# Second attention: the small units between pairs of heads stand at other slots, two together at three of them

## The chip, the cores and the metric

The kernel runs on one core of a Trainium2 chip. A core has TensorE (PE, matmuls and transposes), VectorE (DVE), ScalarE (ACT), GpSimd (POOL) and SyncE (SP, which here only issues DMAs); each works through its own instructions in order and waits for the others by semaphores. The metric is device time in microseconds for one execution, the median of several runs.

## What is computed

Two layers of a small model: 8 sequences of 112 tokens with 256 features, attending to a context of 375 tokens of 128 features. Each layer is a cross attention and a mixture of experts, both on the normalised input and added to it.

```python
x = x + xattn0(layernorm(x), ctx)      # one head
x = x + ffn0(layernorm(x))             # 8 experts, top 2, Sinkhorn routing
x = x + xattn1(layernorm(x), ctx)      # 16 heads of 16 features, with output matrix Wo
x = x + ffn1(layernorm(x))             # 8 experts, top 2, softmax routing

def xattn1(q, k, v):                   # q: [8, 112, 256]
    qh, kh, vh = heads(q @ Wq + bq), heads(k @ Wk + bk), heads(v @ Wv + bv)
    attn = softmax(einsum('bhqd,bhkd->bhqk', qh, kh) / 4)
    return concat(einsum('bhqk,bhkd->bhqd', attn, vh)) @ Wo + bo
```

The change is in the code of `xattn1` alone.

## The kernel before

The program has four stages in a row: first attention, first experts, second attention (here from about 384 us on), second experts. A "batch" is one of the 8 sequences.

**The second attention** is a software pipeline over batches b = 0 to 9 and, in each, over 16 heads h = 0 to 15. While batch b gets its exponentials and its product with the values, batch b + 1 already gets its scores and their maxima. All engines run loops over the same slots (b, h), and the order on each engine is written out by hand.

Per head TensorE does `scores(b + 1, h)` (L892, one matmul of 112 x 375, into one of 3 banks of PSUM) and `shifted(b, h)` (L903, three matmuls that give the transposed scores less the maximum, into one of 2 banks); they stand in pairs of heads. VectorE does `maximum(b + 1, h)` (L1521), which frees the score's bank: score n waits for maximum n − 3. ScalarE does `exponent(b, h)` (L1138), which frees the bank of `shifted`: head n waits for exponential n − 2. At every fourth head TensorE does `values` (L918, 24 small matmuls), the product with the values for a quad of heads.

**The units** are the small steps that each batch needs once or twice. Each is one piece of TensorE work in bank 6 or 7 in turn, and a copy or sum by another engine that empties the bank. Before TensorE does a unit, it waits until the unit two places before it in the order (the one with the same bank) has been emptied (`taken`). The units, with TensorE's line and the engine that empties:
- `xnT1`, `xnT2` (L841): transposes of the normalised x, for the queries and for the router; ScalarE (L1116).
- `q` (L846): the queries; VectorE adds the bias (L1492), then GpSimd makes two half-precision parts of them (L484, L486).
- `place0`, `place1` (L854): the two parts laid out per head, heads 0 to 7 and 8 to 15; ScalarE (L1124). Needs GpSimd's parts.
- `shift0`, `shift1` (L861): the maxima, transposed, for heads 0 to 7 and 8 to 15; VectorE subtracts them from the queries (L1499). Needs the maxima of its half.
- `avT` (L865): the attention's output transposed; VectorE divides by the sums (L1503, L1504).
- `cat` (L869): the result transposed again; ScalarE (L1129). Needs `avT`'s division.
- `wo` (L874): product with Wo; VectorE adds the bias and x (L1508, L1511).
- `logits` (L878): the router's product; VectorE copies (L1513).

The table `UNITS` (L78) gives for slot h the unit and the distance from b to the batch it is for. TensorE does the units of slots h and h + 1 behind the pair of heads h, h + 1 (and behind `values`, where there is one). VectorE and ScalarE do their part of a unit of slot h at h + 1, behind the maximum and the exponential there. `UNIT_ORDER` lists all units in that order, and `UNIT_AT` is a unit's place in it, from which its bank and its semaphore follow. `BEFORE` lists the units done ahead of the pipeline.

VectorE has further steps at fixed slots: `combine` (two sums, L1443 and L1445) at 0, `spread(b + 2, 0, part)` (statistics, L1462 to L1469) at 1 to 3, `normal(b + 2, 0)` (L1478) at 4, `spread(b − 1, 1, part)` at 11 to 13 and `normal(b − 1, 1)` at 15. Between `spread` and `normal` GpSimd takes the root (L475), in its own order behind the parts of the queries. SyncE issues the loads of keys (L339) and values (L346) for later batches when TensorE is done with their buffers.

Below, the start of a batch is TensorE's first score of it in the loop over b.

Of the kernel before, what the change touches and what calls it, by code (L numbers as in the profile page):

```python
# [14 lines left out]
B, T, D = 8, 112, 256  # L15
# [36 lines left out]
class Chain:  # L52
# [19 lines left out]
    def now(self):  # L72
# [2 lines left out]

UNITS = {0: ("xnT2", -2), 2: ("shift1", 0), 3: ("logits", -2), 4: ("avT", -1), 5: ("xnT1", 2), 7: ("cat", -1),  # L78
         8: ("q", 2), 9: ("wo", -1), 10: ("shift0", 1), 12: ("place0", 2), 14: ("place1", 2)}

BEFORE = {-1: (("xnT1", 0), ("q", 0), ("place0", 0), ("place1", 0)), 7: (("xnT1", 1), ("shift0", 0), ("q", 1)),
          11: (("place0", 1), ("place1", 1))}


def unit_order():

    for h in sorted(BEFORE):
        yield from BEFORE[h]
    for b in range(B + 2):
        for h in range(HEADS):  # L90
            if h in UNITS and 0 <= b + UNITS[h][1] < B:
                name, of = UNITS[h][0], b + UNITS[h][1]
                if (name, of) not in sum(BEFORE.values(), ()):
                    yield name, of


UNIT_ORDER = list(unit_order())
UNIT_AT = {unit: at for at, unit in enumerate(UNIT_ORDER)}


def unit_here(b, h):

    if h not in UNITS:
        return None
    name, of = UNITS[h][0], b + UNITS[h][1]
    if not 0 <= of < B or (name, of) in sum(BEFORE.values(), ()):
        return None
    return name, of


def build(nc, a):
    ctx = ExitStack()
    with ctx:
# [431 lines left out]
        def _(pe):  # L545
# [384 lines left out]
            for b in range(B + 2):  # L930
                for h in range(0, HEADS, 2):

                    for k in range(2):
                        if b + 1 < B:
                            scores(b + 1, h + 1 - k)
                        if b < B:
                            shifted(b, h + k)
                    if h % HP == 0:
                        if b < B and h:
                            values(b, h // HP - 1)  # L940
                        elif not h and 0 < b <= B:
                            values(b - 1, QUADS - 1)
                    for k in range(2):
                        if unit_here(b, h + k):
                            unit(*unit_here(b, h + k))
            routing(1)
            experts(1)

# [2 lines left out]
        def _(act):  # L951
# [200 lines left out]
            for b in range(B + 2):  # L1152
                for h in range(HEADS):
                    if b < B:
                        exponent(b, h)
                    if h == 2 and 0 < b <= B:
                        av_out(b - 1)
                    if h and unit_here(b, h - 1):
                        unit(*unit_here(b, h - 1))
            routing(1)  # L1160
            experts(1)

# [2 lines left out]
        def _(dve):  # L1165
# [373 lines left out]
            for b in range(B + 2):  # L1539
                for h in range(HEADS):  # L1540
                    if b + 1 < B:
                        maximum(b + 1, h ^ 1)
                    if h == 0 and b + 2 < B:
                        combine(0, b + 2)
                    if h in (1, 2, 3) and b + 2 < B:
                        spread(b + 2, 0, h - 1)
                    if h == 4 and b + 2 < B:
                        normal(b + 2, 0)
                    if h and unit_here(b, h - 1):
                        unit(*unit_here(b, h - 1))  # L1550
                    if h in (11, 12, 13) and 0 <= b - 1 < B:
                        spread(b - 1, 1, h - 11)
                    if h == 15 and 0 <= b - 1 < B:
                        normal(b - 1, 1)
            dve.wait_ge(S("la_ready"), 2 * B)
            routing(1)
# [74 lines left out]
```

## Time and profile before

| | |
|---|---|
| Median of 3 runs | 671.74 us (670.93 to 672.79) |
| The profiled execution's own time | 666.86 us |
| Its span, first to last instruction | 665.1 us |
| TensorE busy | 542.5 us, 82% |
| VectorE busy | 421.1 us, 63% |
| ScalarE busy | 316.5 us, 48% |
| Second attention, batches 1 to 5 | 15.10 us each, save the first of them |
| Mean granted TensorE clock | 0.84 of full |

The profile is of one execution. A timeline row is a run of instructions of one line: when it started, how long it was busy, engine, line, operation, what it writes and reads, how many; in brackets the idle time of the engine ahead of it and who ended that. A windows row gives a stretch and its length, then busy time and number of instructions of TensorE's matmuls, its weight loads, VectorE, ScalarE and GpSimd in this order, then the granted clock of TensorE (1.00 is full), the DMA share and GB/s.

### The profile page before, as it was taken

The numbers are of one execution on the slowest core, as the hardware profiler recorded it, in microseconds if no ns is written. First come the engines' busy times: TensorE is split into PE (matmuls) and PEld (weight loads), VectorE is DVE, ScalarE is ACT, GpSimd is POOL, SyncE is SP. The second block draws the span as 40 slices with busy tenths as digits, with TensorE's granted clock in tenths as the row PEclk, the third lists the DMA queues.
The fourth block names the chain that finished last, engine by engine and source line by source line (L and its number), as shares of the span: only waits on it lengthen the run. The fifth ranks groups of instructions, "written<-read, shape, count | busy, mean of one in ns | idle before, by whom it ended". The sixth has DMA issues, their size and how long they took to land.

```text
span 665.1 us, 13163 instructions
## 1 busy us (share of the span) xinstructions
PE 542.5 (82%) x3993; PEld 369.6 (56%) x3993; DVE 421.1 (63%) x1168; ACT 316.5 (48%) x751; POOL 125.6 (19%) x155
## 2 busy tenths in 40 slices
PE   6777568876299999999999479999898629999990
PEld 5655444443166666666666347676676326665660
DVE  3565545555067768878788556888885256774454
ACT  1444335445068755455555214565555207883220
POOL 4010020000560000000056510111110027202440
PEclk9767755559589999999999855999997759999995
DMA  8643334355764444535356381333342035620116
GB/s 239 207 142 118 141 110 138 133 160 182 252 156 151 143 134 126 170 97 150 137 180 217 111 219 70 93 95 96 112 132 75 16 127 148 189 96 26 64 65 181
DMA packets 35933, 89.77 MB, mean 135 GB/s; under 512 B 4584, under 2 KB 23472, under 8 KB 35840
## 3 DMA queue, kind: packets, MB, share of 16 engines
q1 hardware_dynamic: 31840, 77.94, 37.2%
q0 software_dynamic: 4032, 11.02, 5.7%
q8 instruction: 38, 0.62, 0.4%
q14 instruction: 23, 0.19, 0.1%
HBM read 68.10 MB, written 22.38 MB: 136 GB/s over the span
## 4 chain that ended last, share of the span: by engine, by line
PE 61%; DVE 20%; issue 6%; DMA 5%; ACT 4%; POOL 2%; SPq 1%; DVEq 0%; POOLq 0%; ACTq 0%
PE bank L771 25%; PE bank L794 11%; DVE region L1521 6%; PE bank L782 4%; PE bank L671 2%; PE bank L918 2%; DMA region<-normal_rows,gi 2%; PE bank L846 2%; PE bank L612 2%; PE bank L740 1%; PE bank L892 1%; DMA keys<-region 1%; PE bank L874 1%; DVE wlo L1225 1%; PE bank L694 1%
## 5 line engine op out<-in xcount | busy, mean ns | idle before, releaser
L771 PE MATMUL bank<-whi,region 128*128 x504 | 172.2, 384 | 0.1
L1225 DVE SCALAR_TENSOR_TENSOR wlo<-stage,whi 128x768 f16<-128x768 f32 x96 | 91.4, 958 | 39.4 <-ACT whi L966 38.9
L1086 ACT ACTIVATE sg<-bank 128x256 f32<-128x256 f32 x126 | 48.4, 384 | 103.7 <-PE bank L771 103.2
L771 PE MATMUL bank<-wlo,region 128*128 x252 | 96.8, 384 | 0.0
L1417 DVE SCALAR_TENSOR_TENSOR hh<-bank,sg 128x256 f32<-128x256 f32 x126 | 53.2, 422 | 59.2 <-ACT sg L1086 53.9
L525 POOL DMA_INDIRECT token_results<-region,si x42 | 47.9, 1140 | 209.2 <-DVE region L1431 208.0
L966 ACT ACTIVATE whi<-stage 128x768 f16<-128x768 f32 x96 | 80.6, 848 | 0.0
L1138 ACT ACTIVATE region<-bank 125x336 f32<-125x336 f32 x128 | 55.0, 455 | 46.0 <-PE bank L903 44.3
L771 PEld LDWEIGHTS bank<-whi,region 128*128 128x128 f16 x504 | 49.8, 99 | 48.4 <-issue 3.0
L1521 DVE TENSOR_REDUCE region<-bank 112x1 f32<-112x375 f32 x128 | 65.1, 538 | 9.9 <-PE bank L892 9.2
L794 PE MATMUL bank<-whi,hThi 128*128 x252 | 68.8, 273 | 1.1 <-DVE hTlo L1423 0.8
L794 PE MATMUL bank<-whi,hTlo 128*128 x252 | 68.7, 273 | 0.0
L794 PE MATMUL bank<-wlo,hThi 128*128 x252 | 68.7, 273 | 0.0
L518 POOL DMA_INDIRECT region<-normal_rows,gi x42 | 42.2, 1005 | 101.8 <-DVE gi L1381 89.6
L1423 DVE TENSOR_TENSOR hTlo<-bank,hThi 128x256 f16<-128x256 f32 x126 | 52.3, 415 | 2.3 <-ACT hThi L1093 2.3
L782 PE MATMUL bank<-ident,hh 128*128 128x128 f32 x252 | 48.4, 274 | 1.1 <-DVE hh L1417 0.9
L1093 ACT CAST hThi<-bank 128x256 f16<-128x256 f32 x126 | 47.1, 374 | 3.9 <-PE bank L782 3.9
L892 PE MATMUL bank<-wlo,region 64*112 64x375 f16 x128 | 41.2, 393 | 6.6 <-DVE region L1521 6.6
L782 PEld LDWEIGHTS bank<-ident,hh 128*128 128x128 f32 x252 | 33.9, 141 | 19.0 <-DVE hh L1417 2.8
L903 PE MATMUL bank<-region,wlo 64*125 64x112 f16 x384 | 41.9, 243 | 1.0 <-ACT region L1138 1.0
L1431 DVE SCALAR_TENSOR_TENSOR region<-bank,region 128x256 f32<-128x256 f32 x84 | 34.9, 415 | 2.4 <-PE bank L794 2.4
L771 PEld LDWEIGHTS bank<-wlo,region 128*128 128x128 f16 x252 | 24.9, 99 | 17.3 <-issue 0.8
(234 smaller groups left out, 860.6 us busy)
## 6 DMA issues: line engine op xcount, KB each, us to landing
stage<-in_wst SPq DMA_DIRECT2D x48, 768.0 KB, 4.1
values<-region SPq DMA_DIRECT2D x8, 750.0 KB
wlo<-keys SPq DMA_DIRECT2D x8, 750.0 KB, 11.3
region<-values SPq DMA_DIRECT2D x8, 750.0 KB
keys<-region SPq DMA_DIRECT2D x24, 187.5 KB
whi<-token_results SPq DMA_DIRECT2D x16, 224.0 KB, 5.6
normal_rows<-xn SPq DMA_DIRECT2D x2, 896.0 KB, 6.3
normal_rows<-xn SPq DMA_DIRECT2D x8, 224.0 KB, 3.1
```

Source lines behind the costliest of these rows:

```text
L525: pool.indirect_dma_start(out=y_dram, out_offset=bass.IndirectOffsetOnAxis(ap=si[:, s:s + 1], axis=0), in_=yacc[:, s, :], in_offset=None). ...
L771: last = pe.matmul(pb[par][:, :], st[:, s, k, :], mvg[:, w, ds(off + k * 2 * FC, 2 * FC)], start=(n == 0), stop=(n == 3 * KD - 1))
L782: last = pe.transpose(pb[2 + par][:, k * 128:(k + 1) * 128], hh[:, par, k * 128:(k + 1) * 128], ident[:])
L794: last = pe.matmul(pb[4 + par][:, 0:D], st[:, par, k, :], mvg[:, w, ds(off + KD * 2 * FC + k * D, D)], start=(n == 0), stop=(n == 3 * (FC ...
L892: pe.matmul(pb[n % 3][0:T, 0:KEYS], qpk[r:r + 64, b % 3, g, :], kpk[r:r + 64, b % 3, g, :], start=True, stop=True).then_inc(S("ss_ps"), 1)
L966: nc.scalar.mul(whi[:, c[0], ds(c[1] * EW + half * (EW // 2), EW // 2)], stage[:, v, half * (EW // 2):(half + 1) * (EW // 2)], WSCALE).the ...
L1086: nc.scalar.activation(sg[:, par, :], pb[par][:, 0:FC], ACT.Silu, scale=1.0 / WSCALE).then_inc(S("silu_ready"), 1)
L1138: nc.scalar.activation(eT[:, n % (2 * HP), :], pb[3 + n % 2][0:KC, 0:NKC * T], ACT.Exp, scale=DK ** -0.5).then_inc(S("e_ready"), 1)
L1225: nc.vector.scalar_tensor_tensor(wlo[:, w, at], stage[:, v, half * (EW // 2):(half + 1) * (EW // 2)], WSCALE, whi[:, w, at], ALU.mult, ALU ...
L1417: nc.vector.scalar_tensor_tensor(hh[:, par, :], pb[par][:, FC:2 * FC], 1.0 / WSCALE, sg[:, par, :], ALU.mult, ALU.mult).then_inc(S("h_read ...
L1423: nc.vector.tensor_tensor(hTlo[:, par, :, :].rearrange("p k n -> p (k n)"), pb[2 + par][:, 0:FC], hThi[:, par, :, :].rearrange("p k n -> p ...
L1521: nc.vector.tensor_reduce(amax[:, half, g, at:at + 1], pb[n % 3][0:T, 0:KEYS], AX.X, ALU.max).then_inc(S("max_ready"), 1)
```

## The change

The units get other slots. `avT` moves from 4 to 6 and `xnT1` from 5 to 6, `cat` from 7 to 8, `wo` from 9 to 10, `q` from 8 to 10 and behind `wo`, `shift0` from 10 to 12 in front of `place0`. `xnT2`, `shift1`, `logits`, `place0` and `place1` stay. A slot may now hold two units, so `unit_here` becomes a generator and the three engines loop over it. VectorE's `normal(b − 1, 1)` moves from slot 15 to 14.

```diff
-UNITS = {0: ("xnT2", -2), 2: ("shift1", 0), 3: ("logits", -2), 4: ("avT", -1), 5: ("xnT1", 2), 7: ("cat", -1),
-         8: ("q", 2), 9: ("wo", -1), 10: ("shift0", 1), 12: ("place0", 2), 14: ("place1", 2)}
+UNITS = {0: (("xnT2", -2),), 2: (("shift1", 0),), 3: (("logits", -2),), 6: (("avT", -1), ("xnT1", 2)), 8: (("cat", -1),),
+         10: (("wo", -1), ("q", 2)), 12: (("shift0", 1), ("place0", 2)), 14: (("place1", 2),)}
...
+def units_here(b, h):
+
+    for name, step in UNITS.get(h, ()):
+        if 0 <= b + step < B and (name, b + step) not in sum(BEFORE.values(), ()):
+            yield name, b + step
...
-                        if unit_here(b, h + k):
-                            unit(*unit_here(b, h + k))
+                        for name, of in units_here(b, h + k):
+                            unit(name, of)
...
-                    if h == 15 and 0 <= b - 1 < B:
+                    if h == 14 and 0 <= b - 1 < B:
                         normal(b - 1, 1)
```

TensorE, from the `values` (bank5) of the third pair of heads in batch 3, before. Bank 7 with 112x128 is `avT`, `xnb` is `xnT1`, `ident` with 128x112 is `cat`:

```order
L918 MATMUL bank5<-region 32x112 x12
L865 MATMUL bank7<-ident,region 112x128 x4
L841 MATMUL bank6<-ident,xnb 128x112 x2
L892 MATMUL bank0<-wlo,region 112x375
L903 MATMUL bank3<-region,wlo 125x112 x3
L892 MATMUL bank1<-wlo,region 112x375
L903 MATMUL bank4<-region,wlo 125x112 x3
L869 MATMUL bank7<-ident,region 128x112 x2
```

The same place after the change, where line numbers are 6 lower:

```order
L912 MATMUL bank5<-region 32x112 x12
L886 MATMUL bank0<-wlo,region 112x375
L897 MATMUL bank3<-region,wlo 125x112 x3
L886 MATMUL bank1<-wlo,region 112x375
L897 MATMUL bank4<-region,wlo 125x112 x3
L859 MATMUL bank7<-ident,region 112x128 x4
L835 MATMUL bank6<-ident,xnb 128x112 x2
```

`avT` and `xnT1` moved behind the next pair of heads, and `cat` one pair further, behind the `values` of that one.

TensorE, from the `values` of the fifth pair to `shift0`, before. `wq1` is `q`, `wo1` is `wo`:

```order
L918 MATMUL bank5<-region 32x112 x12
L846 MATMUL bank6<-xnT,wq1 128x112 x4
L874 MATMUL bank7<-wo1,region 112x256 x2
L892 MATMUL bank1<-wlo,region 112x375
L903 MATMUL bank3<-region,wlo 125x112 x3
L892 MATMUL bank2<-wlo,region 112x375
L903 MATMUL bank4<-region,wlo 125x112 x3
L861 MATMUL bank6<-ident,region 128x112 x4
```

And after, from `wo` (behind the sixth pair) to `place0`:

```order
L868 MATMUL bank6<-wo1,region 112x256 x2
L840 MATMUL bank7<-xnT,wq1 128x112 x4
L886 MATMUL bank0<-wlo,region 112x375
L897 MATMUL bank3<-region,wlo 125x112 x3
L886 MATMUL bank1<-wlo,region 112x375
L897 MATMUL bank4<-region,wlo 125x112 x3
L912 MATMUL bank5<-region 32x112 x12
L855 MATMUL bank6<-ident,region 128x112 x4
L848 MATMUL bank7<-region,place 128x112 x8
```

Between `q` and `place0` there stood two pairs of heads, a `values` and two units; now one pair, a `values` and one unit.

VectorE, from the maximum of slot 9 to the statistics, before (`bq1` is `q`, `bo1` the first add of `wo`, 128x448 `shift0`):

```order
L1521 TENSOR_REDUCE region<-bank2 112x1
L1492 TENSOR_TENSOR region<-bank6,bq1 128x224
L1521 TENSOR_REDUCE region<-bank0 112x1
L1508 TENSOR_TENSOR region<-bank7,bo1 112x256
L1511 TENSOR_TENSOR x<-x,region 112x256
L1521 TENSOR_REDUCE region<-bank1 112x1
L1499 SCALAR_TENSOR_TENSOR region<-bank6,region 128x448
L1169 MEMSET carrier 112x1
L1462 BN_STATS stats<-x 112x6
```

And after, from the maximum of slot 11 to `shift0`:

```order
L1515 TENSOR_REDUCE region<-bank1 112x1
L1502 TENSOR_TENSOR region<-bank6,bo1 112x256
L1505 TENSOR_TENSOR x<-x,region 112x256
L1486 TENSOR_TENSOR region<-bank7,bq1 128x224
L1163 MEMSET carrier 112x1
L1456 BN_STATS stats<-x 112x6
L1515 TENSOR_REDUCE region<-bank2 112x1
L1163 MEMSET carrier 112x1
L1460 BN_AGGR mv<-stats 112x2
L1515 TENSOR_REDUCE region<-bank0 112x1
L1493 SCALAR_TENSOR_TENSOR region<-bank6,region 128x448
```

`q` moved two maxima down and behind `wo`, and `shift0` behind the statistics and two more maxima.

## Rows read from the trace of the kernel before

**Rows 1.** Windows: batch 0, a steady batch, batch 6, batch 7.

```profile
402.11:418.25 16.14, 15.94 (x171) 12.29 (x171) 11.74 (x30) 7.83 (x19) 1.54 (x3) 0.60 0.12 47
447.97:463.07 15.10, 13.64 (x212) 10.48 (x211) 12.96 (x39) 8.71 (x23) 2.08 (x5) 1.00 0.35 104
493.27:506.75 13.48, 11.65 (x192) 8.86 (x190) 11.43 (x31) 8.39 (x22) 0.91 (x2) 1.00 0.45 145
506.75:521.45 14.70, 12.90 (x161) 9.40 (x159) 3.95 (x14) 7.03 (x18) 0.55 (x1) 0.65 0.06 17
```

**Rows 2.** Timeline of TensorE in the steady batch.

```profile
447.97 0.36 PE L892 MATMUL bank<-wlo,region 64*112 64x375 f16 x1
...
449.23 0.41 PE L841 MATMUL bank<-ident,xn 112*128 112x112 f32 x2
...
450.05 0.60 PE L861 MATMUL bank<-ident,region 112*128 112x112 f32 x4
...
450.94 0.36 PE L892 MATMUL bank<-wlo,region 64*112 64x375 f16 x1
...
451.74 0.36 PE L892 MATMUL bank<-wlo,region 64*112 64x375 f16 x1 [0.42 <-DVE region L1521]
...
452.86 0.65 PE L865 MATMUL bank<-ident,region 128*112 128x128 f32 x4
453.73 0.40 PE L841 MATMUL bank<-ident,xnb 112*128 112x112 f32 x2 [0.21 <-DVE la L1513]
...
454.88 0.38 PE L869 MATMUL bank<-ident,region 112*128 112x112 f32 x2 [0.29 <-DVE region L1504]
...
456.62 1.15 PE L846 MATMUL bank<-xnT,wq 128*128 128x112 f32 x8
457.60 1.03 PE L874 MATMUL bank<-wo,region 128*112 128x256 f32 x4
458.56 0.36 PE L892 MATMUL bank<-wlo,region 64*112 64x375 f16 x1
...
460.88 0.57 PE L854 MATMUL bank<-region,place 128*128 128x112 f16 x8
...
462.26 0.36 PE L892 MATMUL bank<-wlo,region 64*112 64x375 f16 x1 [0.51 <-DVE region L1521]
```

**Rows 3.** Timeline of VectorE in the steady batch.

```profile
448.85 0.54 DVE L1521 TENSOR_REDUCE region<-bank 112x1 f32<-112x375 f32 x1
...
452.73 0.54 DVE L1521 TENSOR_REDUCE region<-bank 112x1 f32<-112x375 f32 x1
...
454.65 1.95 DVE L1521 TENSOR_REDUCE region<-bank 112x1 f32<-112x375 f32 x4
457.80 0.39 DVE L1492 TENSOR_TENSOR region<-bank,bq 128x224 f32<-128x224 f32 x1 [1.20 <-PE bank L846]
458.96 0.55 DVE L1521 TENSOR_REDUCE region<-bank 112x1 f32<-112x375 f32 x1 [0.77 <-PE bank L892]
459.43 0.41 DVE L1508 TENSOR_TENSOR region<-bank,bo 112x256 f32<-112x256 f32 x1
459.88 0.42 DVE L1511 TENSOR_TENSOR x<-x,region 112x256 f32<-112x256 f32 x1
```

**Rows 4.** Timeline of GpSimd, a root and the parts of the queries.

```profile
447.78 0.55 POOL L475 TENSOR_TENSOR rstd<-vare,mhalf 112x1 f32<-112x1 f32 x1 [3.56 <-DVE vare L1469]
...
458.26 0.37 POOL L484 CAST region<-region 128x224 f16<-128x224 f32 x1 [5.35 <-DVE region L1492]
458.71 0.61 POOL L486 TENSOR_TENSOR region<-region 128x224 f16<-128x224 f32 x1
```

**Rows 5.** The page's DMA issues: the keys, median time to landing last.

```profile
wlo<-keys SPq DMA_DIRECT2D x8, 750.0 KB, 11.3
```

**Rows 6.** Timeline of TensorE where batch 6 ends and batch 7 starts.

```profile
505.49 0.36 PE L892 MATMUL bank<-wlo,region 64*112 64x375 f16 x1 [0.95 <-DVE region L1521]
...
506.45 0.38 PE L903 MATMUL bank<-region,wlo 64*125 64x112 f16 x3 [0.43 <-ACT region L1138]
```

More of the change, by code:

```diff
@@ L90, in unit_order @@
         for h in range(HEADS):
[L91 to L94, printed above, removed]
+            yield from units_here(b, h)
 UNIT_ORDER = list(unit_order())
 UNIT_AT = {unit: at for at, unit in enumerate(UNIT_ORDER)}
[L101 to L108, printed above, removed]
 def build(nc, a):
@@ L1157, in _ @@
                         av_out(b - 1)
-                    if h and unit_here(b, h - 1):
-                        unit(*unit_here(b, h - 1))
+                    for name, of in units_here(b, h - 1):
+                        unit(name, of)
             routing(1)
@@ L1548, in _ @@
                         normal(b + 2, 0)
-                    if h and unit_here(b, h - 1):
-                        unit(*unit_here(b, h - 1))
+                    for name, of in units_here(b, h - 1):
+                        unit(name, of)
                     if h in (11, 12, 13) and 0 <= b - 1 < B:
                         spread(b - 1, 1, h - 11)
-                    if h == 15 and 0 <= b - 1 < B:
+                    if h == 14 and 0 <= b - 1 < B:
                         normal(b - 1, 1)
```

## The prediction, made before the changed kernel had run

> **How I read it.** The windows by batch come first: in the second attention a steady batch takes 15.10 us, TensorE is busy 13.64 of it and VectorE 12.96, at the full granted clock [rows 1]. Neither fills the batch, so what bounds it is two in-order engines that stop for each other in turn. The TensorE rows of that batch [rows 2] show four stops: 0.42 us before a score matmul (L892), 0.21 before `xnT1` (L841), 0.29 before `cat` (L869), 0.51 before the next to last score; together 1.43. The VectorE rows [rows 3] show two: 1.20 before `q` (L1492) and 0.77 before the maximum after it; 1.97. The time to win is therefore at most about 15.10 − 13.64 = 1.46 us a batch unless work goes away, and none does: the change issues the same matmuls, maxima and copies.
>
> Each stop has its cause in the same rows. TensorE does `q` and `wo` in a row from 456.62 to 458.56; VectorE has run through its four maxima (454.65 + 1.95 = 456.6) and stands until `q` is there at 457.80, and after it until the next score is there at 458.96. Right behind that it has `wo` (two adds, 459.43 and 459.88), `shift0` and the statistics in one clump, so it falls behind, and TensorE waits 0.51 at 462.26 for a maximum. The stop at 453.73 is for the bank of `logits`, which VectorE copies behind a maximum and `normal`. The one at 454.88 comes from `avT` standing one pair ahead of `cat`, which needs VectorE's division of it.
>
> **Working, term by term.** I set t = 0 at the first score of a batch (447.97 in [rows 2]) and walk the new order. Costs are start-to-start from [rows 2]: a pair of heads with `values` 1.26 (447.97 to 449.23), `xnT2` and a pair 0.82 (to 450.05), of which I give the pair 0.47; `shift1` with `logits` 0.89 (to 450.94), `q` 0.98, `wo` 0.96 (457.60 to 458.56). Where a row gives only the busy time I take off the overlap of 0.05 to 0.07 that `wo` shows (1.03 busy): `place` 0.57 to 0.5, `avT` 0.65 to 0.6, `xnT1` 0.40 to 0.33, `cat` 0.38 to 0.31; `shift0`, of as many transposes as `avT`, 0.54. VectorE: 0.46 to 0.49 a maximum (1.95 for four, from 454.65) [rows 3]. A maximum is 0.53 to 0.55 long, and a hand-over takes 0.03 to 0.06, so a score starts 0.59 at the earliest after the maximum three before it has started, and a maximum 0.40 after its score (458.56 to 458.96).
>
> Pairs 0 and 2 are as before: the third pair starts at 2.97 (450.94). Its second score waits for maximum 2. VectorE's lag behind TensorE at the start of a batch was 448.85 − 447.97 = 0.88; the walk gives 0.76 for it at the end of a new batch, so this stop shrinks from 0.42 to about 0.3. The pair's `values` then ends at 4.7, and as no unit follows now, the fourth pair starts at once. Its second score needs maximum 4. That one started at 4.76 (452.73) and now at 4.64, so the score is at 5.23: a **new stop** of about 0.3, which takes the place of the 0.21. `avT` 5.54, `xnT1` 6.14, the fifth pair 6.46. VectorE reaches `avT` at about 6.9, after maximum 7, and `cat`'s input is there at 7.7; meanwhile TensorE does pair 8 and `values` until 7.6. So the 0.29 before `cat` falls to 0.1: what was one pair's distance is now a pair and a `values`. `cat` ends at 8.0, pair 10 at 8.5, ScalarE's copy of `cat` (0.34, started when `cat` ends) is ready at 8.5 too, so `wo` starts at 8.5, `q` at 9.5, pair 12 at 10.5.
>
> On VectorE the clump is now maximum 11, `wo` (from 9.6, two times 0.45), `q`, statistics, maximum 12, maximum 13, `shift0`. `wo` and `q` cost it waits of about 0.2 each, where `q` alone cost 1.20. TensorE meanwhile has the whole of pair 12, `values` and `shift0`, 10.5 to 12.3, and three scores of freedom. Nothing stops at the last two scores, so the 0.51 is **gone**. The step that now matters is `place0`: it needs the two halves of `q` from GpSimd. These take from 458.26 to 458.71 + 0.61 = 459.32, that is 1.13 after `q`'s end at 458.19 [rows 4]. Before, `place0` started 1.56 after they were there. Now `q` ends at 11.06, the halves are there at 12.2, and `place0` comes at 12.3: covered by 0.1 us, by `values` and `shift0` alone. `place1` needs VectorE's `shift0` (the bank two units back): done at 13.0, needed at 13.3. It ends the batch at 13.8.
>
> VectorE's `normal` moved from slot 15 to 14 leaves one maximum (0.46) between GpSimd's input and the use of its root, where two stood; the root takes 0.55 [rows 4], so VectorE waits 0.1. It is in the lag of 0.76 and moves no end. SyncE's queue: the keys of the batch after next are issued when the first `values` matmuls of a batch are done (1.26) and the load of the values has been issued (some 0.5), and have landed 11.3 us later [rows 5], at about 13.0; they are needed at the next batch's start, 15.10 before and 13.8 now. So this costs nothing, with 0.8 us of cover left. ScalarE's work per batch is 8.71 of 15.10 [rows 1]; the copies that move (`xnT1`, `cat`) follow a later exponential, and the matmul that waits for it is two heads on. Nothing.
>
> So a steady batch goes from 15.10 to 13.8: 1.3. The full-clock batches of this kind are 1 to 5: 6.5. Batch 0 has no `avT`, `cat`, `wo` and mostly runs at a mean clock of 0.60 with TensorE busy 15.94 of 16.14 [rows 1]: nothing to win. Batch 6 has no `q` and `place`: its last score waited 0.95 and batch 7's second head 0.43 [rows 6]. Walked in the same way, `shift0` of batch 7 ends on VectorE at 11.34, batch 7's first head starts at 11.4 (it was 0.31 behind 505.49, or 12.5 from 493.27 [rows 1]) and batch 6's last `values` at 11.8, where it was 13.48: 1.7. **Sum: 6.5 + 1.7 = 8.2 us** of the profiled execution's 666.86 (span 665.1). The median of before is 4.9 us above that, with no row that says why; I take the same gain off it, scaled by 671.74 / 666.86: 8.3, which gives 663.5.
>
> **The clock of the last batch.** Batch 7 ran at a mean clock of 0.65 [rows 1], and the clock fell just behind the stops of 0.95 and 0.43 [rows 6]; full is 2.4 GHz and the lower level 1.2. After the change a single stop of about 0.6 is left there. TensorE is busy 12.90 of 14.70 at 0.65; at the full clock that is some 8.4 of work, but ScalarE's 16 exponentials and copies (7.03 busy) with their hand-overs keep it near 11. So 3 more us are to be had if the clock holds. The Trainium skill (TensorE: Matmul & The Clock Gate, "What's actually happening") says that the gate follows how busy the engine has been, and that activity releases it. By this rule fewer stops hold the clock and the sum would be 11.2; by the row alone I can only say that a fall followed two near stops, while the stops of 0.42, 0.21 and 0.29 of a steady batch brought none.
>
> **Rivals.**
> (B) As the walk, and the clock holds in batch 7: 671.7 − 8.3 − 3.0 = 660.4. For it: TensorE is busier everywhere. Against it: 0.6 us of stop are left, and that batch's pairs wait for exponentials at the full clock.
> (C) Half of the gain: hand-overs of 0.1 that the walk rounds away add up, since `cat`, `wo`, `place0` and `place1` each have 0.1 to 0.3 us of cover. Three such stops of 0.2 a batch leave 0.7 of 1.3: 671.7 − 4.2 = 667.5.
> (D) The loop turns out bound as before, the stops only moved, gain within 2 us: 671. For it: 0.3 of new stop is in the walk already, and each stop taken away lets an engine run into the next. Against it: VectorE's 1.20 has a plain cause, and that is removed.
> (E) Slower, by `place0`. VectorE takes `wo` ahead of `q` in one slot; GpSimd, then TensorE, then ScalarE's copy and `place1` follow in line. If the halves come later than the walk has them by w, TensorE waits w − 0.1 each batch, with all that is queued behind `place0`: two scores, `place1`, the next batch. Five batches lose 5 × (w − 0.1) against the gain of 8.2: it decides from w = 1.7, and at w = 2.2 it is 2.3 slower: 674. Against it: GpSimd's two rows are only 0.37 and 0.61 long [rows 4], and w would have to be more than both. The Trainium skill (SBUF — State Buffer, the reading of the diagram) speaks for it: GpSimd and a VectorE operation with two SBUF inputs lock each other out of a shared port. Here the operation with two such inputs, `wo`'s second add, ends before `q`, so by the rule nothing is added; no row shows such an overlap.
>
> That the change doesn't do what it says is ruled out by the order: the rows above stand as the table says.
>
> **Numbers.** Walk as forecast 0.40 (663.5), B 0.24 (660.4), C 0.18 (667.5), D 0.08 (671), E 0.10 (674). Under 0.3% (2 us) a measurement of this kernel can't be told from no change. Faster by more: 0.82, same 0.08, slower 0.10. The range must reach over A, B and C with the error of each, 658.5 to 669.0; that leaves out D and E.
>
> **What would show it.** Right: batches of 13.8 us; no stop before the last score; VectorE waits of 0.2 before `wo` and `q`; a stop at the fourth pair's second score. Wrong: TensorE standing before `place0` for GpSimd or before `place1` for `shift0`; a batch above 14.5; a wait before `cat` of more than 0.3. The clock in batch 7 tells A from B.

## Result, and the profile after

| | before | after |
|---|---|---|
| Median of 4 runs each | 671.34 us (670.90 to 672.79) | 652.13 us (651.43 to 653.14) |
| Profiled execution, and its span | 666.86 us, 665.1 us | 652.35 us, 650.6 us |

The ratio is 0.9711, with a 95% interval of 0.9691 to 0.9732: 19.2 us faster. The forecast was 8.3 us, 663.5, with a range down to 658.5, so the sign was right and the size was less than half.

The windows by batch of the kernel after answer to [rows 1]. The columns are the same: TensorE's matmuls, its weight loads, VectorE, ScalarE, GpSimd, then the granted clock. The rows are batch 0, a steady batch (one period, from the batch's second score), batch 6 and batch 7:

```profile
402.08:416.05 13.97, 13.91 (x172) 10.90 (x172) 11.85 (x30) 7.82 (x19) 1.54 (x3) 0.68 0.14 55
443.40:457.11 13.71, 13.25 (x214) 10.59 (x212) 13.00 (x40) 8.80 (x24) 2.09 (x4) 1.00 0.37 114
484.23:496.46 12.23, 11.39 (x193) 8.82 (x191) 10.94 (x29) 8.20 (x22) 0.32 (x1) 1.00 0.48 155
496.46:506.82 10.36, 9.30 (x161) 6.88 (x159) 3.91 (x14) 7.42 (x19) 0.57 (x2) 1.00 0.10 28
```

With the starts of the batches from both timelines, the spans differ by 14.5 us, and they do so here. (The row at 402.11 in [rows 1], and 402.08 here, starts with the last score ahead of the loop; the loop's own first score follows 0.45 later in both.)

| stretch | before | after | won |
|---|---|---|---|
| up to the start of batch 0's row | 402.11 | 402.08 | 0.0 |
| batch 0 | 16.14 | 13.97 | 2.2 |
| batch 1 | 14.62 | 13.36 | 1.3 |
| batches 2 to 5 | 4 x 15.10 | 4 x 13.70 | 5.6 |
| batch 6, to its last `values` | 13.48 | 12.23 | 1.2 |
| batch 7, to its last `values` | 14.70 | 10.36 | 4.3 |
| all behind it | 143.67 | 143.74 | −0.1 |

The first thing to see is that the instructions did not change and their stops did: in a steady batch TensorE stood 15.10 − 13.64 = 1.46 before and stands 13.71 − 13.25 = 0.46 now, and VectorE is busy 12.96 and 13.00. TensorE's busy time fell by 0.39 with the stops. A matmul ahead of a stop counts with its whole length (0.36 for a score), where in an unbroken row the next one starts 0.22 behind it; so a stop costs more than its bracket shows. The two scores around the 0.42 in [rows 2] start 0.80 apart (450.94 and 451.74). The second thing is the clock column: batch 7 went from 0.65 to 1.00, and batch 0 from 0.60 to 0.68.

TensorE in a steady batch (it starts at 443.11 and ends at 456.82), to be read against [rows 2]:

```profile
443.11 0.36 PE L886 MATMUL bank<-wlo,region 64*112 64x375 f16 x1
...
446.20 0.36 PE L886 MATMUL bank<-wlo,region 64*112 64x375 f16 x1
...
446.68 0.36 PE L886 MATMUL bank<-wlo,region 64*112 64x375 f16 x1
...
448.26 0.36 PE L886 MATMUL bank<-wlo,region 64*112 64x375 f16 x1 [0.18 <-DVE region L1515]
...
450.73 0.38 PE L863 MATMUL bank<-ident,region 112*128 112x112 f32 x2
...
451.64 1.09 PE L868 MATMUL bank<-wo,region 128*112 128x256 f32 x4
452.56 1.04 PE L840 MATMUL bank<-xnT,wq 128*128 128x112 f32 x8
...
454.72 0.60 PE L855 MATMUL bank<-ident,region 112*128 112x112 f32 x4
455.37 0.55 PE L848 MATMUL bank<-region,place 128*128 128x112 f16 x8
...
456.82 0.36 PE L886 MATMUL bank<-wlo,region 64*112 64x375 f16 x1
```

Of the stops of 0.42, 0.21, 0.29 and 0.51 none is left that the view marks, and one of 0.18 is new, before the fourth pair's second score. The view marks no stop below 0.15: the old one of 0.42 is still there with about 0.1 (the two scores at 446.20 and 446.68), and `place0` waits too, as the next rows show. `cat` starts 7.62 into the batch, `wo` 8.53, `q` 9.45, `place0` 12.26; the walk had 7.7, 8.5, 9.5 and 12.3.

VectorE around the clump, to be read against [rows 3]:

```profile
452.77 0.42 DVE L1502 TENSOR_TENSOR region<-bank,bo 112x256 f32<-112x256 f32 x1 [0.32 <-PE bank L868]
453.23 0.43 DVE L1505 TENSOR_TENSOR x<-x,region 112x256 f32<-112x256 f32 x1
453.70 0.39 DVE L1486 TENSOR_TENSOR region<-bank,bq 128x224 f32<-128x224 f32 x1
...
455.36 0.62 DVE L1493 SCALAR_TENSOR_TENSOR region<-bank,region 128x448 f16<-128x448 f32 x1
...
456.25 0.55 DVE L1515 TENSOR_REDUCE region<-bank 112x1 f32<-112x375 f32 x1 [0.21 <-PE bank L886]
```

GpSimd's cast and subtraction there, to be read against [rows 4]:

```profile
454.16 0.37 POOL L478 CAST region<-region 128x224 f16<-128x224 f32 x1 [6.31 <-DVE region L1486]
454.61 0.62 POOL L480 TENSOR_TENSOR region<-region 128x224 f16<-128x224 f32 x1
```

VectorE's stops of 1.20 and 0.77 are gone; it now stands 0.32 before `wo`, nothing before `q`, and 0.21 before the batch's last maximum. GpSimd's parts are ready at 454.61 + 0.62 = 455.23, and `place0` starts 0.14 behind that, at 455.37. This looks like a cover of 0.1 us, but it is none. The same 0.14 to 0.15 stands between the parts and `place0` in all six batches of this profile, and also in the kernels below where the view marks a wait there, while before it was 1.56 (459.32 to 460.88). It is the hand-over itself: TensorE now waits for GpSimd in every batch, so briefly that the view marks nothing.

Batch 0 differs by where the clock rises. Two half-microsecond windows of the kernel before (the third number from the right is the clock):

```profile
414.50:415.00 0.50, 0.50 (x8) 0.43 (x6) 0.40 (x2) 0.11 (x1) 0.20 (x1) 0.50 0.00 0
415.00:415.50 0.50, 0.50 (x6) 0.41 (x4) 0.50 (x2) 0.50 (x2) 0.42 (x2) 0.88 0.00 0
```

And two of the kernel after:

```profile
410.50:411.00 0.50, 0.50 (x20) 0.50 (x16) 0.44 (x1) 0.28 (x1) 0.00 (x0) 0.50 0.00 0
411.00:411.50 0.50, 0.50 (x18) 0.32 (x11) 0.00 (x0) 0.00 (x0) 0.00 (x0) 0.94 0.00 0
```

From 1.2 to 2.4 GHz at 415.1 before and at 411.0 after: four microseconds earlier, of which two come back, since the same work takes 1.7 to 1.8 times as long at the lower clock (`q` 2.05 us for 1.15, the `values` of one quad 1.35 for 0.78). Ahead of the rise the two orders differ by one stop. Before:

```profile
408.21 0.61 PE L841 MATMUL bank<-ident,xnb 112*128 112x112 f32 x2 [0.15 <-DVE xnb L1478]
```

After, where `xnT1` stands one pair later and waits for nothing:

```profile
408.77 0.63 PE L835 MATMUL bank<-ident,xnb 112*128 112x112 f32 x2
```

In the new order TensorE has no stop at all from 407.50 to the rise at 411.06; the old one has this one in the same part of the batch. That it is the stop that delays the rise is what `av_early` below bears out.

And where batch 6 ends, after has one stop where [rows 6] shows two:

```profile
496.14 0.39 PE L897 MATMUL bank<-region,wlo 64*125 64x112 f16 x6 [0.78 <-DVE region L1493]
```

### The profile page after: what moved, and what is told of

Its sections match the earlier page's. It is cut to its first block, busy times and chain, and to the rows that moved or that the text cites. A ratio compares the mean times of both kernels' runs of the same rounds, so it can differ in the third digit from the quotient of the medians.

```text
span 650.6 us, 13157 instructions
## 1 busy us (share of the span) xinstructions
PE 538.4 (83%) x3993; PEld 369.0 (57%) x3993; DVE 421.8 (65%) x1168; ACT 317.3 (49%) x751; POOL 125.6 (19%) x155
## 4 chain that ended last, share of the span: by engine, by line
PE 67%; DVE 16%; issue 6%; ACT 4%; DMA 4%; POOL 2%; SPq 0%; DVEq 0%; POOLq 0%; ACTq 0%
PE bank L765 25%; PE bank L788 11%; PE bank L776 4%; PE bank L912 3%; DVE region L1515 3%; PE bank L886 2%; PE bank L665 2%; DMA region<-normal_rows,gi 2%; PE bank L897 2%; PE bank L606 2%; PE bank L734 2%; PE bank L868 1%; PE bank L840 1%; PE bank L848 1%; DVE wlo L1219 1%
## 5 line engine op out<-in xcount | busy, mean ns | idle before, releaser
L1132 ACT ACTIVATE region<-bank 125x336 f32<-125x336 f32 x128 | 53.3, 455 | 23.1 <-PE bank L897 21.8
L897 PE MATMUL bank<-region,wlo 64*125 64x112 f16 x384 | 39.8, 235 | 0.9 <-DVE region L1493 0.8
## 6 DMA issues: line engine op xcount, KB each, us to landing
wlo<-keys SPq DMA_DIRECT2D x8, 750.0 KB, 11.2
```

The lines of the kernel that those rows point to most:

```text
L897: last = pe.matmul(pb[3 + n % 2][0:KC, j * T:(j + 1) * T], kpk[r:r + 64, b % 3, g, j * KC:(j + 1) * KC], qpk[r:r + 64, b % 3, g, :], start ...
L1132: nc.scalar.activation(eT[:, n % (2 * HP), :], pb[3 + n % 2][0:KC, 0:NKC * T], ACT.Exp, scale=DK ** -0.5).then_inc(S("e_ready"), 1)
```

## Experiments

My theory when I planned the experiments: the gain has two parts. One is the loop's own stops, 1.4 us a batch. The other is TensorE's clock, which falls at the end of batch 6 in the old order and stays up in the new one. The rivals are named in each expectation. A table `NEW_IN` of batches makes mixed kernels possible, since both tables give each unit to the same batch:

```diff
+NEW_IN = (1, 2, 3, 4, 5)
...
-    for name, step in UNITS.get(h, ()):
+    for name, step in (UNITS if b in NEW_IN else OLD).get(h, ()):
...
-                    if h == 14 and 0 <= b - 1 < B:
+                    if h == (14 if b in NEW_IN else 15) and 0 <= b - 1 < B:
```

### The kernel before once more

> The kernel before, unchanged, looked at once more. Its profiled execution took 666.9 us, 4.5 less than the median of 671.3 of its other runs. If that execution had a luckier clock than the usual one, another profile shows the same batches of 15.10 us, but a longer stretch at 1.2 GHz in batch 0, 6 or 7, some 4 us longer in the second attention, at about 671. If instead the second attention is again 4.5 us quicker than the median, or the difference sits in another stage, the clock in those batches has nothing to do with it.

Measured: 670.86 us for 670.62 of the other copy, the same. The runs of before reach from 666.8 to 672.9 here, and over all sets of runs from 664.4 to 675.2. Its profiled execution took 668.27 and shows the same steady batches of 15.10 and the same 14.69 for batch 7 at a clock of 0.65. This profile, too, is quicker than the median of its runs (by 2.6 us), so it did not decide what the longer ones look like. That is seen only in kernels below that keep the old order in batch 6: in the profiles of `new_in_1to5` and `new_in_0` and, for the stretch behind batch 7, of `q_late`.

### The new slots in batches 1 to 5

The diff above.

> The new slots in batches 1 to 5 alone, the old ones in 0, 6, 7 and behind. Theory 1 (two separate gains: the stops of the steady batches, and the clock, which batch 6's own order decides): batches 2 to 5 at 13.70, batch 7 still falls to 1.2 GHz, 6.8 us less than before, 664.5. Rival (the denser steady batches by themselves keep the clock up through batch 7): 6.8 + 4.3 or more less, 660 or below.

Measured: 664.29 us, ratio 0.9894 (0.9849 to 0.9939), 6.3 us less. Batches 2 to 5 took 13.70 each. Batch 7 took 16.62 us and was at 1.2 GHz throughout:

```profile
499.12:515.74 16.62, 14.82 (x160) 10.76 (x159) 3.85 (x14) 7.03 (x18) 0.55 (x1) 0.50 0.10 28
```

From the start of batch 1 to batch 6's last `values` this kernel is 6.6 us shorter than before. This is the gain that I had forecast for these batches, alone and without the clock. This profile (664.35) stands at the median of its runs (664.29), and batch 7 takes 16.62 us in it where before's profile has 14.70, and the stretch behind batch 7 takes 146.9 where before's has 143.7. With the 6.6 us added back it comes to 670.9, which is the usual run of before (670.62 on the same chip).

### The new slots from batch 6 on

```diff
-NEW_IN = (1, 2, 3, 4, 5)
+NEW_IN = (6, 7, 8, 9)
```

> The old slots in batches 0 to 5, the new ones from batch 6 on. Theory 1: the steady batches stay at 15.10, batch 6 is 1.25 shorter and batch 7 holds 2.4 GHz, 4.3 shorter: at least 5.6 us less than before, 665.7, and up to 10 less if the usual run of before loses more to the clock than its profiled one. Rival (the clock does not hang on batch 6): 1.3 us less, 670.

Measured: 662.00 us, ratio 0.9877 (0.9845 to 0.9908), 8.6 us less, with five steady batches untouched at 15.10. Batch 7 at the full clock:

```profile
504.73:515.09 10.36, 9.30 (x162) 6.88 (x159) 3.90 (x14) 7.42 (x19) 0.57 (x2) 1.00 0.10 28
```

Batch 6 itself is 1.4 us shorter. The other 7 us are not the order of a steady batch: batch 7 takes 10.36 for 14.7 to 16.6.

### The old slots in batch 6 alone

```diff
-NEW_IN = (1, 2, 3, 4, 5)
+NEW_IN = (0, 1, 2, 3, 4, 5, 7, 8, 9)
```

> The new slots in all batches but 6, which has the old ones. Theory 1: the stop at batch 6's end comes back, the clock falls in batch 7, and 5 to 6 us of the 19 are lost: about 657.5. Rival (the clock holds through the density of the batches ahead): only batch 6's own 1.25 is lost, 653.4.

Measured: 655.46 us, 3.8 us more than after (651.64 in its second set of runs), between the two expectations. Its profile is the surprise. Batch 6 has the old stops to the hundredth, and yet the clock holds in batch 7. Two rows of its timeline:

```profile
496.70 0.36 PE L890 MATMUL bank<-wlo,region 64*112 64x375 f16 x1 [0.95 <-DVE region L1519]
...
497.66 0.38 PE L901 MATMUL bank<-region,wlo 64*125 64x112 f16 x3 [0.43 <-ACT region L1136]
```

The window of its batch 7:

```profile
497.96:508.24 10.28, 9.26 (x160) 6.88 (x158) 3.49 (x13) 7.08 (x18) 0.34 (x1) 1.00 0.09 25
```

`new_in_1to5` has the same two stops behind the same five batches, and there the clock fell:

```profile
497.76 0.36 PE L890 MATMUL bank<-wlo,region 64*112 64x375 f16 x1 [0.95 <-DVE region L1519]
...
498.72 0.47 PE L901 MATMUL bank<-region,wlo 64*125 64x112 f16 x3 [0.43 <-ACT region L1136]
```

So the stops alone do not decide the fall; that they are needed for it is what the fillers below test. The two kernels differ up to there in batch 0 alone, and with it in the time between the clock's rise and the stops: 411.1 to 496.7 in one, 413.5 to 497.8 in the other. Of the 3.8 us, 1.4 are batch 6 and 1.7 lie behind batch 7.

### The new slots in batch 0 alone

```diff
-NEW_IN = (1, 2, 3, 4, 5)
+NEW_IN = (0,)
```

> The new slots in batch 0 alone. Theory 1 (the clock rises earlier there, at 411.0 in both profiles with the new batch 0 and at 413.5 to 415.6 in the four with the old one): the rise comes at about 411 again, batch 0 is 2 us shorter, 2 to 4 us less than before: 668. Rival (the early rise was the phase in which these two happened to run): no change against before, rise at 414 to 415.

Measured: 661.18 us, ratio 0.9873 (0.9841 to 0.9904), 7.7 us less, far more than expected. Its runs are of two kinds: four from 660.5 to 661.8, and one, the profiled one, at 670.1. That profile has the rise at 412.5 (411 was expected) and batch 0 shorter by 1.4 us, two stops of 0.95 and 0.42 at the end of batch 6, and the lower clock in all of batch 7:

```profile
505.20:521.81 16.61, 14.81 (x159) 10.74 (x158) 3.76 (x14) 7.03 (x18) 0.55 (x1) 0.50 0.10 28
```

It is also longer behind batch 7, 146.6 us for 143.7 in before's profile, and the clock rises in the second experts 34.1 us behind the last `values` for 30.2. A batch 7 of 10.4 and a tail of 143.6 would be 6.3 and 3.0 less, which is the 9 us between its runs; no profile of a quick run of it was taken, so this is argued and not shown. Three kernels with the new slots in one part each won 6.3, 8.6 and 7.7, together 22.6, more than the whole change. The fall in batch 7 can be avoided only once: `new_from_6` avoids it in its profile, and the quick runs of `new_in_0` would have to avoid it too.

### Fillers in the old order

If the stops let the clock fall, matmuls whose result nobody reads must hold it, without any change in the order of the units. The edits, against before:

```diff
+            def filler(n, w):
+                for i in range(n):
+                    pe.matmul(w[:, 0:T], wq1[:, 0, 0:128], wq1[:, 1, 0:T], start=True, stop=True)
...
+                        if b == 6 and h + k == 15:
+                            pe.wait_ge(S("wo_used"), b)
+                            filler(4, pb[6 + UNIT_AT["xnT2", b - 1] % 2])
                         if b + 1 < B:
                             scores(b + 1, h + 1 - k)
+                        if b == 7 and h + k == 1:
+                            filler(2, pb[6 + UNIT_AT["xnT2", b - 2] % 2])
                         if b < B:
                             shifted(b, h + k)
```

> The kernel before, in its old order, with filler matmuls that nobody reads: four where TensorE stands 0.95 before the last score of batch 6 and two where it stands 0.43 in batch 7, 0.98 and 0.49 long, so that they fill these stops and delay almost nothing. Theory 1 (those stops let the clock fall): batch 7 holds 2.4 GHz, 10.4 for 14.7 to 16.6, and the median is 4 to 8 us below before, 664. Rival (the gain in batch 7 came with the new order, not with the stops): no change, or 0.5 us slower.

Measured: 665.27 us against 669.88, ratio 0.9942 (0.9915 to 0.9970). The fillers (line L927) stand where the stops were, and the stops are gone:

```profile
502.85 1.15 PE L927 MATMUL bank<-wq 128*128 128x112 f32 x8
503.93 0.36 PE L892 MATMUL bank<-wlo,region 64*112 64x375 f16 x1
503.93 0.53 PE L903 MATMUL bank<-region,wlo 64*125 64x112 f16 x6
504.39 0.70 PE L927 MATMUL bank<-wq 128*128 128x112 f32 x4
```

The window of its batch 7:

```profile
505.32:516.74 11.42, 9.13 (x160) 6.67 (x158) 3.72 (x14) 7.03 (x18) 0.55 (x1) 1.00 0.08 22
```

Six matmul calls, 12 records with 1.85 us of busy time, make the kernel 4.6 us faster. This is the cleanest evidence for the clock: the order is the old one, the steady batches are at 15.10, and batch 7 is at 11.4 for 14.7.

### Which of the moves carries the loop

Three kernels with one part each. First before with `q` alone moved (the lines of the table that change):

```diff
-         8: ("q", 2), 9: ("wo", -1), 10: ("shift0", 1), 12: ("place0", 2), 14: ("place1", 2)}
+         9: (("wo", -1),), 10: (("q", 2), ("shift0", 1)), 12: (("place0", 2),), 14: (("place1", 2),)}
```

> The kernel before with q alone moved, from slot 8 to 10, behind wo and in front of shift0. Theory 1 (by the walk, VectorE's stop of 1.20 before q only moves to maximum 10, since TensorE then does wo ahead of pair 10; and place0 now waits for GpSimd's parts by 0.4): a batch at about 14.9 for 15.10, 1 us less in all, 670. Rival (the stop before q is what costs the loop): most of the 1.4 a batch is won by this alone, 664.

Measured: 669.26 for 668.83, the same (0.9955 to 1.0017). A batch took 14.83 us (14.9 forecast), so 1.2 us are won in batches 1 to 5 and lost in the spread of the runs. TensorE stops before `place0`, 0.7 where I had 0.4:

```profile
461.73 0.56 PE L848 MATMUL bank<-region,place 128*128 128x112 f16 x8 [0.71 <-POOL region L480]
```

Then after with `avT`, `xnT1` and `cat` back:

```diff
-UNITS = {0: (("xnT2", -2),), 2: (("shift1", 0),), 3: (("logits", -2),), 6: (("avT", -1), ("xnT1", 2)), 8: (("cat", -1),),
+UNITS = {0: (("xnT2", -2),), 2: (("shift1", 0),), 3: (("logits", -2),), 4: (("avT", -1),), 5: (("xnT1", 2),), 7: (("cat", -1),),
```

> The kernel after with avT, xnT1 and cat back at slots 4, 5 and 7. Theory 1: the stops before xnT1 (0.2) and cat (0.3) come back and the new stop in pair 6 goes: a batch at 14.15 for 13.70, so 2.3 us more than after: 654.4. Rival (avT's place is what carries the gain): a batch at 14.7 or more, 657 or more.

Measured: 658.67 us, 7.0 more than after, for 2.3 expected. The loop did as forecast: two of its steady batches took 14.13 and 14.12, with the stops of 0.22 and 0.29 back; in batch 5 the first score stood 0.36 for the keys' DMA (474.97), so the cover that the prediction gave the keys is thin. Of the rest, 2.1 us are batch 0, where the clock rose at 415.0 and not at 411, 1.0 us is batches 6 and 7, which have the stops around `avT` and `cat` too, and 1.3 lie behind batch 7. In batch 0 there is no `avT` and no `cat`, so there this kernel differs from after by the place of `xnT1` alone, and before's stop is back:

```profile
408.33 0.61 PE L835 MATMUL bank<-ident,xnb 112*128 112x112 f32 x2 [0.15 <-DVE xnb L1472]
```

All 17 profiles agree with it. With `xnT1` at slot 5 of batch 0 (8 profiles) the clock rises for good 11.6 to 13.3 us behind the loop's first score, and with `xnT1` at slot 6 (9 profiles) 8.0 to 10.3 us behind it.

And after with `shift0` back:

```diff
-         10: (("wo", -1), ("q", 2)), 12: (("shift0", 1), ("place0", 2)), 14: (("place1", 2),)}
+         10: (("wo", -1), ("q", 2), ("shift0", 1)), 12: (("place0", 2),), 14: (("place1", 2),)}
```

> The kernel after with shift0 back at slot 10, behind wo and q. Theory 1: VectorE has it before the statistics and maximum 12, yet the last two scores need maxima 11 and 12 only, with 0.4 of cover: a batch at 13.7 to 13.8, after's time within 1 us, 652.5. Rival (the clump of wo, q and shift0 on VectorE brings the 0.51 before the last score back): 14.2 a batch, 654.6.

Measured: 653.73 us, 2.1 more than after, but batches of 13.70 to the hundredth. `shift0`'s move carries nothing in the loop, and one row says why. `place0` stands at the same time as in after, 0.14 behind GpSimd's parts (455.30), only that TensorE now stands idle ahead of it instead of doing `shift0` there:

```profile
455.44 0.55 PE L848 MATMUL bank<-region,place 128*128 128x112 f16 x8 [0.19 <-POOL region L480]
```

Of the 2 us 1.6 lie behind batch 7: 145.4 in this profile, 143.6 and 143.7 in the two of after. There the clock rises in the second experts 33.5 us behind the last `values` for 30.5 and 30.7. Over all 17 profiles this stretch goes with that rise: 143.6 to 144.6 us where it comes 29.2 to 31.2 behind, 144.5 to 145.5 at 31.5 to 33.5, and 146.6 to 146.9 at 34.1 to 34.4. What sets the rise there is open.

### The cover of `place0`

```diff
+                pool.tensor_copy(qhl[:, 0, :, :], qf[:]).then_inc(S("q_again"), 1)
+                pool.wait_ge(S("q_again"), b + 1)
                 pool.tensor_copy(qhl[:, 0, :, :], qf[:]).then_inc(S("q_hi"), 1)
```

> The kernel after with GpSimd's first copy of the queries done twice: 0.45 us later parts for place0 in each batch. Theory 1 (place0 is covered by about 0.1 us only): TensorE waits 0.35 to 0.45 before place0 in batches 0 to 5, of which nearly all reaches the batch: 14.1 for 13.70, 2 us more than after. Rival (the cover is larger than read): below 0.2 a batch, 1 us or less.

Measured: 655.87 us, 4.2 more than after. A batch took 14.13 (14.1 forecast), and the stop is where rival E had it:

```profile
443.89 0.55 PE L850 MATMUL bank<-region,place 128*128 128x112 f16 x8 [0.47 <-POOL region L482]
```

0.45 us more on an engine that is busy 2.1 of 13.7 us cost 0.43 us a batch; with the cover of 0.1 that I had expected it would have been 0.35. So `place0` has no cover in after, as the hand-over of 0.14 said. Rival E had its mechanism right, and TensorE does wait for the parts; only the wait is too short to make the kernel slower. Of the other 2 us, 0.8 lie ahead of the loop, where the same copies are done for the first two batches, 0.5 in batch 0 and 0.7 behind batch 7.

### After once more, and fillers in the new order

> The kernel after, unchanged, for the spread of its runs and its clock edges beside those of before. Theory 1 (before mostly has the clock at 1.2 GHz for the whole of batch 7 and late in rising in the second experts, after has neither): all runs of after within 2 us of 652.1, batch 7 at 10.4, the tail behind it at 144 to 145.5. Rival (its four runs were lucky in the clock): some runs at 656 or above.

Measured: 651.64 us, four runs from 651.3 to 653.1, ratio 0.9746 (0.9711 to 0.9780) beside its own runs of before. Its eight runs, in two sets, lie within 1.8 us. The first four of before spread over 1.9 us as well, but its sets of 13 runs on four chips over 4.7 to 9.1.

Then the new order with 36 matmuls that nobody reads ahead of the first units, and batch 6's fillers left out:

```diff
+            filler(36, pb[6])
             for name, of in BEFORE[-1]:
                 unit(name, of)
```

> The kernel after with 36 filler matmuls (8.8 us at the full clock) between the first experts and the second attention's first unit, where TensorE stands 10 us. Theory 1 (the second attention starts at 1.2 GHz because of that stand): the clock is still high at the first scores, and the 2.9 us that batch 0's half-clock stretch and some of the 17 us of prologue lose are won back: 1 to 4 us less than after, 650. Rival: the prologue's own stops (1.7 before place) let it fall again at once, no change.

Measured: 650.32 us, 1.3 less than after on the same chip, with runs that overlap those of after (649.7 to 652.7). The clock fell at 385 for 376, was up again from 395 to 399, and rose for good at 409.0 for 410.3. The last is not the fillers' doing, since it rose at 409.0 in `fill_tail` below too, which has none here. That the prologue's own stops let it fall again is likely, not shown.

The tail: fillers where TensorE waits for the experts' table and for the first gathered rows. The kernels of the tail ran as a set of their own on another chip, so they are compared by their gain on the before beside them.

```diff
+                if lay:
+                    filler(7, pb[5])
                 pe.wait_ge(S("te_ready"), lay + 1)
...
+                if lay:
+                    filler(6, pb[5])
                 turn_x(0)
+                if lay:
+                    filler(2, pb[5])
                 turn_x(1)
```

> The kernel before in its old order, with the fillers of batch 6 and 7 and those of the tail. Theory 1 (what is left between the sum of the loop's gains and the 18 to 19 us is the clock in batch 7 and in the first tiles of the second experts, which comes late in most runs of before): 1 to 3 us below the kernel with the batch 6 fillers alone (665.3), 663. Rival (the tail has nothing to do with it): 665.3.

Measured, in the old order with batch 6's fillers: 662.44 for 669.14, ratio 0.9904 (0.9876 to 0.9933): 6.7 us less, where batch 6's fillers alone gave 4.6. The intervals of the two overlap, and the stretch behind batch 7 is only 0.7 us shorter in the profile (144.0 for 144.7), so the tail's share in before is likely, not shown.

> The kernel after with filler matmuls where TensorE stands in the routing behind the second attention: 7 before it waits for the experts' table (a stand of 4.0 us at 1.2 GHz), 6 before the first gathered rows (3.4) and 2 before the second (1.2). Theory 1 (the second experts start at 1.2 GHz in after, 534.8 to 537.3 in its profile): they start at the full clock, the tail behind batch 7's last values shrinks from 144 to about 142.5, and the runs come closer together: 1 to 2 us less than after. Rival (the experts' first tiles wait for gathers anyway): no change.

Measured in the new order: 651.93, ratio 0.9744 for 0.9746 of the plain kernel after: no change. In this profile the clock was up from 525.0 to 528.5, fell again, and rose for good only at 535.3.

> The kernel after with the fillers ahead of the second attention and those of the tail. If the two gains add: 1.3 from the first and 1 to 2 from the second, 649. This is the version that should beat both kernels.

Measured: 651.01 us, ratio 0.9717 (0.9647 to 0.9786), where 649 was expected. No filler beats the plain kernel after by more than the spread.

## Why the prediction was wrong, point by point

The step that failed is the term for TensorE's clock. The prediction put it at nothing in batch 0, at nothing in the sum and 3 us as a rival in batch 7, and at nothing in the 4.9 us between the profiled execution and the median. The runs showed 2.2, 4.3 and 4.7 us in these three places, 11.2 together, and 10.9 were missing.

- **The steady batches** were right. The walk had 13.8 for 15.10, the profile 13.70. The stop before the fourth pair's second score came (0.3 forecast, 0.18 seen), that before the third pair's shrank (0.3 forecast, about 0.1 seen), those before `xnT1` and the last score went. VectorE waits 0.32 before `wo` and not at all before `q`, where 0.2 was forecast for each. By itself this is worth 6.3 us of the median (`new_in_1to5`), for 6.5.
- **`place0` was not covered.** The walk read a start 0.1 behind the parts as cover, since it took a hand-over as 0.03 to 0.06 throughout. In these profiles it is 0.05 to 0.07 where TensorE waits for a bank, and 0.14 to 0.15 where `cat`, `wo`, `place0` or the head behind `shift0` waits for what another engine wrote. The missing 0.1 did not show in the sum. The ceiling of 1.46 us a batch was no ceiling either: 1.40 were won with 0.46 of idle time left, since a stop costs more than its bracket shows.
- **Batch 6** was right to half a microsecond: 1.2 for 1.7. One stop of 0.78 is left where I had about 0.6: `shift0` ends on VectorE 11.8 us into the batch and not 11.3.
- **Batch 0: "nothing to win"** was wrong. I read that TensorE was busy 15.94 of 16.14 and took its work as given. But it ran at half clock for most of it, and a busy engine at half clock can still win. With `xnT1` one pair later a stop of 0.15 ahead of the rise is gone, and the clock rises 8.5 us behind the loop's first score for 12.6. It won 2.2 us.
- **Batch 7: the clock held.** This was rival B, with 0.24, and its price was set too low: 3 us, though 14.70 less the 11 of "ScalarE keeps it near 11" are 3.7, and the batch took 10.36. TensorE's work at the full clock was 9.30 and not 8.4, since it doesn't scale with the clock. And 14.7 is likely not what the batch took in the usual run of before. I argued B from the size of the remaining stop, and this is only half the mechanism: the same stops of 0.95 and 0.43 brought a fall in five profiles (before, `before_again`, `new_in_1to5`, `new_in_0`, `q_late`) and none in that of `old_in_6`. Why is open.
- **From the span to the median: the largest part of the miss.** I wrote of the 4.9 us between the profiled execution and the median that no row says why, and took the same gain off both. That difference belongs to what the change takes away. Before's profiled execution was a quick one; the kernel after has no such difference (652.35 profiled, 652.13 median). 14.5 us between the profiles are therefore 19.2 between the medians. That the 4.9 us are a whole batch 7 at 1.2 GHz (16.6 for 14.7) and a tail of 146.6 to 146.9 for 143.7, together 4.8 to 5.1, is put together from the profiles of `new_in_0` and `new_in_1to5`; none of the longer executions of before was profiled.

So the sum should have read 6.9 for batches 1 to 5, 1.2 for batch 6, 2.2 for batch 0, 6.3 for batch 7 and 3 for the tail of the usual run: 19.6, for 19.2 measured. Rivals C and D did not happen, E's wait is there, too short to show in the sum, and it cost time only when it was made longer.

The Trainium skill (TensorE: Matmul & The Clock Gate, "What's actually happening") says that the window in which the monitor judges TensorE's activity is free-running and does not start anew with a kernel. The runs fit this and do not prove it: `new_in_0`, one program, took 661 us in four runs and 670 in one, and in the five profiles with a fall it came from the very end of the second stop to 1.6 us behind it. The price was in the rows: 14.70 us at a clock of 0.65.

## What to carry to other kernels

Where a profile shows the granted clock below 1.00 on a busy TensorE, count that stretch as time to be won, and price it by the same work at the full clock. Where the profiled execution stands apart from the median, the difference is a term of the sum to be explained, and a change that takes away stops may remove it. For a loop of in-order engines, a walk from start to start with measured hand-overs was good to 0.1 us in 13.8. Measure the hand-over for each kind of wait by itself: a start that follows its input by just one hand-over is a wait and not cover, even where the view marks nothing.

## What the runs showed of the hardware

- Matmuls with 1.85 us of busy time, whose result nobody reads, put into stops of 0.95 and 0.43 us, made a program that was unchanged otherwise 4.6 us faster (`fill_6`).
- The same two stops, behind the same five batches, let the clock fall in one kernel (batch 7 16.62 us) and not in another (10.28). The programs differed only in batch 0, 80 us and more earlier.
- At 1.2 GHz batch 7 takes 16.6 us, at 2.4 GHz 11.4 in the same order with fillers ahead of it (`fill_6`) and 10.3 to 10.4 in the new one; TensorE's busy time is 14.8, 9.1 and 9.3. The factor of the busy time is 1.6 and not 2. By rows: a score takes 0.56 and 0.36, the `values` of a quad 1.35 and 0.78, `q` 2.05 and 1.15.
- From the end of VectorE's or ScalarE's reading of a bank to TensorE's next matmul into it there were 0.05 to 0.07 us; from the end of VectorE's, ScalarE's or GpSimd's writing to the matmul of `cat`, `wo`, `place0` or a head that reads it, 0.14 to 0.15 (`place0` behind GpSimd: 455.23 to 455.37).
- The later the clock rose in the second experts (29.2 to 34.4 us behind the last `values`), the longer the stretch behind batch 7 took (143.6 to 146.9 us).
- GpSimd's two steps took 0.37 and 0.62 us while VectorE ran beside them (454.16 to 455.23), and 0.37 and 0.61 in [rows 4], where VectorE stood through the first.
